# A four-layer graph network on one core: layer 2's second projections split into keys before the gathers, queries behind them, values and skip inside the score sweep

## What was changed

The node stage now makes h and, of the second projections, the keys only; h is kept in `acc` instead of a buffer for one chunk, and only t_k2 is stored in it, from two alternating halves of `kv`. GpSimd's gathers of L2D start when the keys are stored. TensorE then makes the queries of all 25 blocks from `acc`, with VectorE copying them out, before it begins the score sweep. Inside the sweep, two blocks per group of 32 tiles, ScalarE copies a block of h into `late_h`, TensorE multiplies it by the 384 columns of Wv and Ws behind the queries of halves 0 and 2, and VectorE copies the results out behind the scores of halves 1 and 3. SyncE stores the values of a group during the next group. The gathers of L2F wait for those stores as well.

```diff
--- before.py
+++ after.py
@@ -242,9 +242,8 @@
 
         xlT = carve(3200, [CN])
         qT = carve(3840, [2, CN])
-        h1T = carve(2560, [4, CN])
         flT = carve(5120, [2, CN], bf16)
-        wl2 = carve(7552, [4, 896])
+        wk2 = carve(7552, [4, 256])
         rec_s_words = rec[0][:, :, :].rearrange("p t w -> p (t w)")
         bl2 = rec_s_words[:, 0:896]
         flags = rec_s_words[:, 896:896 + 12 * NB].rearrange("p (b f) -> p b f", f=12)
@@ -268,6 +267,9 @@
         wqT = carve(4608, [4, P])
         wkT = view(h2T, 1696, [4, 129])
         qk_w = wq1
+        wq2 = [view(wq1, 0, [2, 256]), view(bigf, 3 * NP + CB * 512, [2, 256])]
+        wvs2 = view(h2T, 0, [4, 384])
+        late_h = view(h2T, 1536, [2, 512])
         qk_b = sb("qk_b", [P, 4])
         w3T = sb("w3T", [P, 2, 128])
         rows3 = sb("rows3", [P, 4, 128])
@@ -309,10 +311,9 @@
         VAR = 6
         N1 = NLN + 3
         N2 = NLN
-        N2B = 3 * CB
         N3 = 2 * NLN + 4
         DONE, at_ = {}, 0
-        for stage, per in (("n0", NLN), ("n1", N1), ("n2", N2), ("n2b", N2B), ("n3", N3), ("n4", 2)):
+        for stage, per in (("n0", NLN), ("n1", N1), ("n2", N2), ("n3", N3), ("n4", 2)):
             DONE[stage] = at_
             at_ += CH * per
 
@@ -338,8 +339,8 @@
         ROOTS = {"n0": 0, "n1": CH, "n2": 2 * CH, "n3": 3 * CH}
         HT = {"n0": 0, "n1": CH, "n2": 2 * CH, "n3": 3 * CH, "n4": 4 * CH}
         MM = {"n0": 0, "n1": CH + 1, "n3": 2 * CH + 1, "n4": 3 * CH + 1}
-        STORED = {"n0": 0, "n2": CH + 1, "n2b": 2 * CH + 2, "n3": 3 * CH + 3}
-        FILLED = {"n2": 0, "n2b": CH, "n3": 2 * CH}
+        STORED = {"n0": 0, "n2": CH + 1, "n2b": 2 * CH + 2, "late": 3 * CH + 3, "n3": 3 * CH + 3 + G}
+        FILLED = {"n2": 0, "n2b": CH, "late": 2 * CH, "n3": 2 * CH + G}
         FREE = {"n2": 1, "n2b": 2, "n3": 3}
         ROOTD = float(F) ** -0.5
 
@@ -516,18 +517,44 @@
             rel_rows("L2A", 1)
 
             sp.wait_ge(ph("scored"), SCORED["L2A"])
-            for n, (c, nm) in enumerate(((0, "q"), (256, "k"), (512, "v"), (768, "s"))):
+            sp.dma_start(wk2, a["L2_gnn_Wk2"].rearrange("(h p) f -> p h f", p=P)).then_inc(ph("wl2"), 16)
+            for n in (0, 1):
+                sp.dma_start(wq2[n], a["L2_gnn_Wq2"][n * 256:n * 256 + 256, :].rearrange("(h p) f -> p h f", p=P)).then_inc(ph("wl2"), 16)
+            for c, nm in ((0, "q"), (256, "k"), (512, "v"), (768, "s")):
                 w = 128 if nm == "s" else 256
-                sp.dma_start(wl2[:, :, c:c + w], a[f"L2_gnn_W{nm}2"].rearrange("(h p) f -> p h f", p=P)).then_inc(ph("wl2"), 16)
                 sp.dma_start(bl2[:, c:c + w], a[f"L2_gnn_b{nm}2"].partition_broadcast(P)).then_inc(ph("wl2"), 16)
-            with sp.Fori(0, CH) as i:
+            for i in range(CH):
                 sp.wait_ge(ph("node_filled"), FILLED["n2b"] + i + 1)
-                sp.dma_start(table_rows(t_k2, i), kv[:, :, 0:256]).then_inc(ph("n2b_table"), 16)
-                sp.dma_start(table_rows(t_v2, i), kv[:, :, 256:512]).then_inc(ph("n2b_table"), 16)
-                sp.wait_ge(ph("n2b_table"), i * 32 + 32)
+                sp.dma_start(table_rows(t_k2, i), kv[:, :, 256 * (i % 2):256 * (i % 2) + 256]).then_inc(ph("n2b_table"), 16)
+                sp.wait_ge(ph("n2b_table"), i * 16 + 16)
                 sp.sem_inc(ph("node_stored"), 1)
             sp.wait_ge(ph("stage_free"), FREE["n2b"])
-            rel_rows("L2D", 1)
+
+            def rel_row_l2d(i, h):
+                sp.wait_ge(ph("rel_used"), rel_rounds["L2D"] * G * S4 + half_no(i, h) + 1)
+                rows_h = relT_dram[1][tiles_of(i, h), :].rearrange("t e -> (t e)")
+                sp.dma_start(relB[:, h % 2, :], rows_h.partition_broadcast(P)).then_inc(s_relB[h % 2], 16)
+
+            def values_out(i, blocks):
+                sp.wait_ge(ph("node_filled"), FILLED["late"] + i + 1)
+                sp.sem_inc(s_gate, 1)
+                sp.dma_start(t_v2[ds(i * 2 * P, blocks * P), :].rearrange("(b p) f -> p b f", p=P),
+                             kv[:, 0:blocks, 256:512]).then_inc(ph("v2_table"), 16)
+                sp.wait_ge(ph("v2_table"), i * 16 + 16)
+                sp.sem_inc(ph("node_stored"), 1)
+
+            rel_row_l2d(0, 0)
+            rel_row_l2d(0, 1)
+            sp.dma_start(wvs2[:, :, 0:256], a["L2_gnn_Wv2"].rearrange("(h p) f -> p h f", p=P)).then_inc(ph("wl2"), 16)
+            sp.dma_start(wvs2[:, :, 256:384], a["L2_gnn_Ws2"].rearrange("(h p) f -> p h f", p=P)).then_inc(ph("wl2"), 16)
+            for h in (2, 3):
+                rel_row_l2d(0, h)
+            with sp.Fori(1, G) as i:
+                for h in range(S4):
+                    rel_row_l2d(i, h)
+                    if h == 1:
+                        values_out(i - 1, 2)
+            values_out(G - 1, NB - 2 * (G - 1))
 
             node_table("n3", t_h3, vs)
 
@@ -656,10 +683,11 @@
             gathers("L2A", 1, t_h2, F, ring)
             gate(ph("scored"), SCORED["L2A"])
             gathers("L2C", 1, t_h2, F, ring)
-            gate(ph("n2b_table"), 32 * CH)
+            gate(ph("n2b_table"), 16 * CH)
             gate(ph("stage_free"), FREE["n2b"])
             gathers("L2D", 1, t_k2, 256, ring256)
             gate(ph("scored"), SCORED["L2D"])
+            gate(ph("v2_table"), 16 * G)
             gathers("L2F", 1, t_v2, 256, ring256)
             gate(ph("n3_table"), 16 * CH)
             gate(ph("stage_free"), FREE["n3"])
@@ -1234,26 +1262,37 @@
             dve.sem_inc(ph("kept"), 1)
 
 
-            dve.wait_ge(ph("wl2"), 128)
+            dve.wait_ge(ph("wl2"), 112)
             link(V.tensor_scalar(bl2[:, 0:256], bl2[:, 0:256], ROOTD, None, ALU.mult))
             dve.sem_inc(ph("node_stored"), 1)
             for i in range(CH):
-                s = Steps(dve, ph("node_dve"), i, N2B, DONE["n2b"])
                 for b in range(CB):
-                    dve.wait_ge(ph("n2b_mm"), (i * CB + b) + 1)
-                    if b == 0:
-                        dve.wait_ge(ph("node_stored"), STORED["n2b"] + i + 1)
-                    pa, pb = ps[:, 6 * ((i * CB + b) % 2), :], ps[:, 6 * ((i * CB + b) % 2) + 1, :]
-                    s.did(V.scalar_tensor_tensor(q2[:, ds(i * CB + b, 1), :], pa[:, 0:256].unsqueeze(1), ROOTD, bl2[:, 0:256].unsqueeze(1),
-                                                 ALU.mult, ALU.add))
-                    s.did(V.tensor_tensor(kv[:, b, 0:256], pa[:, 256:512], bl2[:, 256:512], ALU.add))
-                    s.did(V.tensor_tensor(kv[:, b, 256:512], pb[:, 0:256], bl2[:, 512:768], ALU.add))
-                    V.tensor_tensor(s2[:, ds(i * CB + b, 1), :], pb[:, 256:384].unsqueeze(1), bl2[:, 768:896].unsqueeze(1),
+                    n = i * CB + b
+                    dve.wait_ge(ph("n2b_mm"), n + 1)
+                    if b == 0 and i >= 2:
+                        dve.wait_ge(ph("node_stored"), STORED["n2b"] + i)
+                    V.tensor_tensor(kv[:, b, 256 * (i % 2):256 * (i % 2) + 256], ps[:, 6 * (n % 2), 0:256], bl2[:, 256:512],
                                     ALU.add).then_inc(ph("n2b_evac"), 1)
                 dve.wait_ge(ph("n2b_evac"), i * CB + CB + 2)
                 dve.sem_inc(ph("node_filled"), 1)
-                s.end()
             dve.sem_inc(ph("stage_free"), 1)
+            for n in range(NB):
+                dve.wait_ge(ph("n2b_mm"), NB + n + 1)
+                V.scalar_tensor_tensor(q2[:, n, :], ps[:, 4 + n % 4, 0:256], ROOTD, bl2[:, 0:256], ALU.mult, ALU.add).then_inc(ph("n2b_evac"), 1)
+            dve.wait_ge(ph("n2b_evac"), 2 * NB + 2)
+            dve.sem_inc(ph("q2_ready"), 1)
+
+            def late_values(i, n):
+                dve.wait_ge(ph("late_mm"), i * 2 + n + 1)
+                if n == 0:
+                    dve.wait_ge(ph("node_stored"), STORED["late"] + i)
+                V.tensor_tensor(kv[:, n, 256:512], ps[:, 4 + n, 0:256], bl2[:, 512:768], ALU.add)
+                V.tensor_tensor(s2[:, ds(i * 2 + n, 1), :], ps[:, 4 + n, 256:384].unsqueeze(1), bl2[:, 768:896].unsqueeze(1),
+                                ALU.add).then_inc(ph("late_evac"), 1)
+
+            def late_filled(i, blocks):
+                dve.wait_ge(ph("late_evac"), i * 2 + blocks + 2)
+                dve.sem_inc(ph("node_filled"), 1)
 
             def one_hots_l2d(i, h):
                 dve.wait_ge(sig("L2D", "_looked"), nth("L2D", i, h) + 1)
@@ -1285,7 +1324,17 @@
                 V.tensor_copy(alpha[:, tiles_of(i, h), 0:2], aS[:, sl, 0:2]).then_inc(sig("L2D", "_scored"), 1)
 
             one_hots_l2d(0, 0)
-            with_next(dve, scores_l2d)
+            with dve.Fori(0, G - 1) as i:
+                for h in range(S4):
+                    scores_l2d(i, h, (i, h + 1) if h < S4 - 1 else (i + 1, 0))
+                    if h % 2:
+                        late_values(i, h // 2)
+                late_filled(i, 2)
+            for h in range(S4):
+                scores_l2d(G - 1, h, (G - 1, h + 1) if h < S4 - 1 else None)
```

(54 more changed lines are left out.)

## The program it belongs to

```python
def transformer_conv(x, src, dst, Wq, bq, Wk, bk, Wv, bv, Ws, bs, H, C, concat):
    q = (x @ Wq + bq).reshape(n, H, C)
    k = (x @ Wk + bk).reshape(n, H, C)
    v = (x @ Wv + bv).reshape(n, H, C)
    alpha = jnp.einsum('ehc,ehc->eh', q[dst], k[src]) / jnp.sqrt(jnp.float32(C))
    amax = jax.ops.segment_max(alpha, dst, num_segments=n)
    ...
    p = jnp.exp(alpha - amax[dst])
    denom = jax.ops.segment_sum(p, dst, num_segments=n) + 1e-16
    out = jax.ops.segment_sum(p[:, :, None] * v[src], dst, num_segments=n)
    out = out / denom[:, :, None]
    out = out.reshape(n, H * C) if concat else out.mean(axis=1)
    return out + x @ Ws + bs
...
h = transformer_conv(x, src, dst, Wq1, bq1, Wk1, bk1, Wv1, bv1, Ws1, bs1, 4, 128, True)
h = jax.nn.relu(h)
out = transformer_conv(h, src, dst, Wq2, bq2, Wk2, bk2, Wv2, bv2, Ws2, bs2, 2, 128, False)
```

## Where the time went without the edit

| what | value |
|---|---|
| time, median of 3 | 6306.6 us (6306.47 to 6312.12) |
| the profiled execution's own time | 6324.2 us |
| its span | 6322.4 us |
| TensorE matmul busy | 3112.5 us (49%) |
| VectorE busy | 3196.4 us (51%) |
| ScalarE busy | 1013.7 us (16%) |
| GpSimd busy | 4311.9 us (68%) |
| chain that ended last | POOL 48%, issue 28%, DVE 11%, PE 7%, DMA 2% |
| 4330 to 4410 us (node stage): PE busy, granted clock | 79.02 of 80 us, 1.00 |
| 4600 to 4800 us (score sweep L2D): PE, DVE, POOL busy, granted clock | 127.47, 122.51 and 155.26 of 200 us, 0.71 |
| 4800 to 5045 us (score sweep L2D): the same | 163.72, 147.70 and 177.75 of 245 us, 0.65 |

### One profiled run, no edit

One profiled execution on the slowest core, in us unless ns is written; L12 is line 12 of the kernel. 1 busy time (PEld: TensorE's weight loads), 2 busy tenths in 40 slices (PEclk: granted clock), 3 DMA queues, 4 the chain that ended last, 5 costly groups with the idle time before them and its releaser, 6 DMA issues.

```text
span 6322.4 us, 75370 instructions
## 1 busy us (share of the span) xinstructions
PE 3112.5 (49%) x16552; PEld 2140.9 (34%) x16561; DVE 3196.4 (51%) x6381; ACT 1013.7 (16%) x3725; POOL 4311.9 (68%) x4783
## 2 busy tenths in 40 slices
PE   3434345433335702444777557779766633323333
PEld 2333344423325602443333222224333333322333
DVE  8888322232235842333788888881366653352111
ACT  1121000000000000000355446660000022210000
POOL 1787777767777776776577747750477677736774
PEclk9999999955555555665999879999766655555666
DMA  2212111221123503333222311120344433321222
GB/s 55 62 24 66 41 48 48 47 27 26 26 16 75 110 1 69 79 80 65 65 77 76 74 31 47 47 38 25 93 127 128 110 94 97 98 54 43 51 51 42
DMA packets 238933, 384.52 MB, mean 61 GB/s; under 512 B 98245, under 2 KB 124338, under 8 KB 238770
## 3 DMA queue, kind: packets, MB, share of 16 engines
q0 software_dynamic: 146208, 263.16, 18.9%
q1 hardware_dynamic: 92666, 120.69, 7.2%
HBM read 363.52 MB, written 20.04 MB: 61 GB/s over the span
## 4 chain that ended last, share of the span: by engine, by line
POOL 48%; issue 28%; DVE 11%; PE 7%; DMA 2%; DVEq 1%; POOLq 1%; ACT 0%; SPq 0%; ACTq 0%; PEldq 0%
POOL work L614 36%; POOL rec_by_dst L575 6%; POOL rec_by_src L575 4%; DVE acc L1214 3%; PE ps L1866 2%; PE ps L1899 1%; POOL idx_slot L609 1%; PE ps L1901 1%; PE ps L1694 1%; DVE work L1218 1%; DVE work L715 1%; DVEq L368 1%; DVE work L761 1%; PE ps L1686 0%; DMA work<-t_v,idx_slot 0%
## 5 line engine op out<-in xcount | busy, mean ns | idle before, releaser
L614 POOL DMA_INDIRECT work<-t_v,idx_slot x1248 | 1270.7, 1018 | 366.3 <-issue 332.0
L614 POOL DMA_INDIRECT work<-t_h,idx_slot x1248 | 1217.6, 976 | 442.3 <-issue 324.6
L1629 PE MATMUL ps<-work 128*128 128x128 f32 (+1 forms) x2496 | 659.5, 447 | 718.7 <-DMA work<-t_v,idx_slot 369.2
L1629 PEld LDWEIGHTS ps<-work 128*128 128x128 f32 x2496 | 588.3, 331 | 766.6 <-issue 742.7
L817 DVE TENSOR_TENSOR work<-rec_d,iota_f 128x1024 f32<-128x1024 f32 (+1 forms) x208 | 255.1, 1227 | 649.6 <-PE ps L1629 457.9
L817 DVE TENSOR_TENSOR work<-rec_s,iota_f 128x1024 bf16<-128x1024 f32 x104 | 127.4, 1225 | 804.0 <-PE ps L1629 803.4
L1866 PE MATMUL ps<-work 128*128 128x512 f32 x832 | 436.1, 674 | 155.6 <-DVE work L1218 137.6
L575 POOL DMA_INDIRECT rec_by_src<-sc_rec_s,sc_idx x400 | 427.7, 1069 | 115.5 <-issue 106.3
L614 POOL DMA_INDIRECT work<-t_xl,idx_slot x416 | 413.9, 995 | 120.1 <-issue 111.0
L614 POOL DMA_INDIRECT work<-t_k,idx_slot x416 | 402.8, 968 | 120.1 <-issue 111.0
L575 POOL DMA_INDIRECT rec_by_dst<-sc_rec_d,sc_idx x400 | 403.5, 1009 | 115.5 <-issue 106.7
(11 more groups left out here) (379 smaller groups left out, 5995.1 us busy)
## 6 DMA issues: line engine op xcount, KB each, us to landing
work<-relT_by_dst SPq DMA_DIRECT2D x156, 256.0 KB
work<-t_v,idx_slot POOLq DMA_INDIRECT x1248
work<-t_h,idx_slot POOLq DMA_INDIRECT x1248
work<-relT_by_src SPq DMA_DIRECT2D x52, 256.0 KB
work<-dloT_by_src SPq DMA_DIRECT2D x52, 256.0 KB
work<-loT_src SPq DMA_DIRECT2D x50, 256.0 KB
work<-loT_dst SPq DMA_DIRECT2D x50, 256.0 KB
work<-t_xl,idx_slot POOLq DMA_INDIRECT x416
```

What stands on the lines that cost most here:

```text
L614: nc.gpsimd.indirect_dma_start(landing[:, h * HU + k, 0:width], None, table, bass.IndirectOffsetOnAxis(ap=idx_slot[:, h * HU + k:h * HU + ...
L1629: ins = M.matmul(psum_blocks[:, ds(b, 1), 0:width], oh[:, s, :], ring[:, h * HU + k, 0:width].unsqueeze(1), start=False, stop=False)
```

## Forecast, written ahead of the run

TensorE was taken to bound the node stage and GpSimd's gathers the score sweep. Terms of -107 (columns), -1 (last store) and +4 us (ring wait) sum to -104, so 6203 us, range 6192 to 6224.

## Timing with the edit

Faster: a run takes 1.5% less time than it did.

The changed kernel took 6213.98 us (median of 4, 6207.65 to 6216.82) against 6309.25 us (median of 4) for the kernel before: ratio 0.9848, 95% interval 0.9831 to 0.9865, so 85 to 107 us faster, 95 us by the medians. Span of the profiled execution: 6215.0 us against 6322.4 us.

A forecast was written before the change was run, and what follows sets the result against it.

The forecast's parts named there:

- The columns taken out: Node stage: only keys stay ahead of the gathers, 4.30 us less per block, 107 us less over 25 blocks.
- The doubt that weight loads would show at 256 columns: TensorE's products: weight loads showing at 256 columns may cost some more; no size given.
- The last store: Before the first gather: one table stored instead of two, at most a few of 4.77 us, counted as 1 us.
- The wait when the ring is full: Score sweep's start: queries and a first half of scores outlast the 32-slot ring; GpSimd waits about 4 us once.
- The late products, values and skip made inside the sweep: Score sweep: 2.58 us per block, at most 5.2 at half clock, covered by VectorE's waits of 3.7 us a half.
- The way to the other side: Score sweep: value stores delay rel rows, over 2.1 us a half, 109 us or more, ending about 6320 us; slower 0.02.

The follow-up runs named there:

- the two comparisons: The changed kernel against the kernel before, measured twice without further edits: first 6213.98 us, ratio 0.9848; once more 6205.78 us, ratio 0.9844.

## Review

### Why the prediction was right

**The cause.** The forecast was 104 us less, 6203 us; the two comparisons gave 95 and 101 us less, the first at 6214 us. The gain is that GpSimd begins the gathers of the score sweep earlier: it had waited for 25 blocks times 896 columns of second projections, and now waits for 256 of the columns. In the profiled executions the stage up to the first gather fell from 227.6 to 117.4 us. That its start is what counts, and not where TensorE's work lies as such, was shown by one more gate: with the gathers held back until the queries were made, and every engine's work left alone, the kernel took 6241.1 us instead of 6205.8 us. The 35.3 us are 41.5 us of later start less 6.3 us of shorter sweep. Between the profiled executions before and after, 107.4 us in all, 110.2 us were won up to the first gather, 7.8 us lost in the sweep, and the other 5.0 us lie before the stage and behind the sweep.

**The columns taken out (right).** The forecast took 1.72 us per block for the keys, half of the 3.44 us for queries and keys, and so 107 us for 25 blocks. The chain shows 8.64 us per chunk, 1.73 us per block, in place of 30.1 us: 107.3 us less. Going by columns holds since TensorE made each chunk's products back to back, at a granted clock of 1.00 on both sides. The doubt that weight loads would show at 256 columns was not borne out: they took 190 ns each, under 216 ns between the records. The Trainium skill, TensorE: Matmul & The Clock Gate, section "Step-by-step: what each phase is for", says that the engine pulls a weight load ahead of matmuls in flight when it goes to the array's background buffer or to other rows; this trace agrees, as 40 records with a load each take 8.64 us, 0.216 us a record, with no time added for the loads. The Trainium skill, FP8 and Floating Point Precision, section "TensorE Precision Notes", says that true float32 takes four passes through the array. An estimate with it, at one column a cycle: 256 columns cost 1024 cycles, 0.427 us at 2.4 GHz; the trace has 0.432 us per product.

**The last store (right in kind, too small).** One table in place of two was put at 1 us. From TensorE's last product to the first gather 5.5 us pass now and 8.3 us passed before: 2.8 us.

**The wait when the ring is full (right in kind, under-sized).** The forecast said 4 us, once; it was 7.6 us, and the only wait of that kind. The terms that it listed would even have given 1 us: 43 us of queries less 8 us of head start, 7 us for the first half of scores, less 41 us of ring. The head start was taken from the old kernel (8.3 us from TensorE's last product to the first gather) and is 5.5 us, as the store that sets it became shorter: what was won there was lost again here. And 2.1 us were left out, in which VectorE copies the last queries out and makes the first one-hots before TensorE can begin to look queries up. The trace: queries end at 4417.7 us, the first product of the sweep starts at 4419.8 us, and the half is free at 4427.2 us, 47.5 us after the first gather, while the ring was filled in 40.2 us.

**The late products, values and skip made inside the sweep (right, to some 2 us).** The forecast held that VectorE's waits for gathers, 3.7 us a half, cover two blocks of values and skip per group. Next to nothing shows: with the gathers held back until the queries were made, where the wait for the ring is gone, the sweep took 533.7 us with the late products in it, 2.3 us more than the 531.4 us before, and nothing shows whether these belong to them. Made twice on TensorE they left the time at 6206.0 against 6205.8 us, and the sweep at 540.4 against 540.0 us. The reason is in the order of work. TensorE's queries do not need the gathers, and by the program up to four of them can be ready when the keys land; the late block falls into the time when TensorE would wait for VectorE and VectorE for the gathers, as these lines of the changed kernel show, in which VectorE still waits 3.55 us for a gather behind a late block:

```profile
4650.18 2.84 PE L1975 MATMUL ps<-h2T 128*128 128x384 f32 x8 [0.29 <-PE ps L1985]
...
4652.85 1.89 PE L1985 MATMUL ps<-big,work 128*128 x8
...
4654.95 0.76 DVE L1316 TENSOR_TENSOR ps<-ps,work 128x256 f32<-128x256 f32 x2 [3.55 <-DMA work<-t_k,idx_slot]
```

Made four times, 10.3 us a block, they stretch two halves from 20.4 to 23.1 us, every second time to 24.6 us, and the sweep grows by 80.5 us.

**The way to the other side (not seen).** The forecast priced a case in which the stores of values hold up the rows for the one-hots and cost over 2.1 us a half, 109 us or more in all, and put its end at about 6320 us; 109 us on 6203 us is 6312 us. In the sweep GpSimd waited for nothing but its own issue, its indices and the 7.6 us, so no such cost shows.

**The two places compared.** Extra TensorE work of 43 us between the first gather and the first score (queries made twice) cost 44.4 us; 64 us inside the sweep cost 0.2 us. Before the first score the ring gives 40 us of cover, which the queries use up; a wait of GpSimd there was not made good, as GpSimd is the engine that sets the sweep: with the queries made twice it waited 50.8 us for the ring in place of 7.6 us, and the sweep took 584.1 us in place of 540.0 us. Inside the sweep the cover comes anew with every half.

### What to carry to other kernels

Where a producer engine sets a sweep's pace, ask of each piece of work ahead of it only whether the producer needs it to start, and move the rest behind the start. Count its room twice: once for the lead, which is what the ring holds, less the time of the first half that has to be freed; and once per period, which is the producer's time less the consumers' own. Waits by releaser hint at how much is left: with the late products doubled VectorE's idle time stayed at 163 us, but its waits for gathers, the room that more work could still take, fell from 108.4 to 33.9 us; with the products made four times the waits for gathers were gone and the time grew.

### What the runs showed of the hardware

In the profiled executions TensorE's granted clock in the score sweep was 0.71 and 0.65 before and 0.90 to 0.84 after (mean matmul of the query look-up 575 and 459 ns). The late products now fill part of TensorE's idle time, and the sweep begins straight behind the queries at 1.00; which of the two raised the clock was not tested, and the second profiled execution of the changed kernel had less of it. These are stretches of the kernel after, first two of one execution, then one of the other (us, PE, PEld, DVE, ACT and POOL busy, clock, DMA share, GB/s):

```profile
4480.00:4600.00 120.00, 80.59 (x243) 47.84 (x244) 82.31 (x238) 3.78 (x6) 93.32 (x106) 0.90 0.46 135
4600.00:4800.00 200.00, 128.29 (x393) 77.14 (x393) 126.63 (x367) 6.30 (x10) 155.11 (x176) 0.91 0.48 135
```

```profile
4600.00:4800.00 200.00, 145.07 (x390) 82.69 (x389) 131.31 (x379) 6.29 (x10) 155.23 (x177) 0.80 0.46 134
```

The higher clock bought no time, since GpSimd's gathers set the pace: its busy time in 4600 to 4800 us is 155.11 us after and 155.26 us before, and the sweep takes 539.2 us in the one execution and 540.0 us in the other. It is the same elsewhere where GpSimd sets the pace: from 700 to 1200 us the clock was 1.00 before and 0.50 after, with 394.85 and 394.79 us of GpSimd busy. Where TensorE and VectorE set it, the clock does cost: with the late products made four times, TensorE needed 7.06 us from the first looked-up query of a half to the late block at 0.55 and 5.91 us at 1.00, and of the 24.6 us that such a pair of halves took, where the others took 23.1 us, these are 1.15 us.
